# Dense layers: the two sums of a group in the two halves of TensorE's columns, and the matrix stored by load chunks

### What does this kernel compute?

```python
for i in range(N_LAYERS):                       # 3
    msg = x[src] * edge_atten
    agg = segment_sum(msg, dst, num_segments=n)
    h = agg + x
    h = h @ W1[i] + b1[i]
    mu, var = mean(h, axis=0), var(h, axis=0)
    h = relu((h - mu) * rsqrt(var + BN_EPS) * gamma[i] + beta[i])
    x = relu(h @ W2[i] + b2[i])
```

### What does the change do?

In `dense_layers` the second sum moves from partitions 0 to 63 to partitions 64 to 127 of its PSUM bank, and both sums are 448 columns wide in place of 512 and 384. The order of the products stays: first sum, second sum, for each source tile. The identity products that add `h` become 14 of 64 columns. In `scatter_rows` the stores are laid out so that a chunk is one piece of DRAM, contiguous in each partition; each store is split in two, one for each tile of the pair, and SyncE's loop is unrolled.

```diff
-        self.at = dram("at", [NTP, 2, P, NT, CAP])
+        self.at = dram("at", [NBLK + 1, CHUNKS, P, 2 * NB, CHI, CAP])
...
-                        a.wait_ge(stored[half], j * 16)
+                        a.wait_ge(stored[half], j * 32)
...
-            def store(j, k):
+            for j in range(PAIRS):
                 for half in range(2):
                     sp.wait_ge(evacuated, (j * 2 + half + 1) * PU + LEAD)
-                    sp.dma_start(c.at[bass.ds(j * 2, 2), half:half + 1].rearrange("b h p n t -> p (b h) (n t)"),
-                                 stag[half][:, :, :, :].rearrange("p b n t -> p b (n t)")).then_inc(stored[half], 16)
-
-            each_pair(sp, store)
+                    for b in range(2):
+                        group, place = (2 * j + b) // NB, (2 * j + b) % NB
+                        sp.dma_start(c.at[group, :, :, place * 2 + half].rearrange("h p n t -> p h (n t)"),
+                                     stag[half][:, b, :, :].rearrange("p (h n) t -> p h (n t)", h=CHUNKS))\
+                            .then_inc(stored[half], 16)
...
-        chunk = [sb(f"chunk{k}", [P, NB, 2, CHI, CAP]) for k in range(RING)]
+        chunk = [sb(f"chunk{k}", [P, 2 * NB, CHI, CAP]) for k in range(RING)]
...
-        ps_sum = [(c.psP[0:F, 2 * r, 0:4 * P], c.psP[0:F, 2 * r + 1, 0:3 * P]) for r in range(2)]
+        ps_sum = [(c.psP[0:F, 2 * r, 0:SC], c.psP[F:P, 2 * r + 1, 0:SC]) for r in range(2)]
...
-                sp.dma_start(chunk[n % RING][:, :, :, :, :].rearrange("p b h n t -> p (b h) (n t)"),
-                             c.at[g * NB:(g + 1) * NB, :, :, h * CHI:(h + 1) * CHI, :]
-                             .rearrange("b h p n t -> p (b h) (n t)")).then_inc(loaded[n % RING], 16)
+                sp.dma_start(chunk[n % RING][:, :, :, :], c.at[g, h]).then_inc(loaded[n % RING], 16)
...
-                            pe.matmul(ps_sum[n % 2][0], c.h[:, s, :], chunk[m % RING][:, 0:4, :, q, :],
+                            pe.matmul(ps_sum[n % 2][0], c.h[:, s, :], chunk[m % RING][:, 0:NB, q, :],
                                       start=(s == 0), stop=False, skip_group_check=True)
-                            mm = pe.matmul(ps_sum[n % 2][1], c.h[:, s, :], chunk[m % RING][:, 4:NB, :, q, :],
+                            mm = pe.matmul(ps_sum[n % 2][1], c.h[:, s, :], chunk[m % RING][:, NB:2 * NB, q, :],
                                            start=(s == 0), stop=False, skip_group_check=True)
...
-                    for t in range(NB):
-                        mm = pe.matmul(ps_sum[n % 2][t // 4][:, t % 4 * P:(t % 4 + 1) * P], c.h[:, i * NB + t, :],
-                                       c.ident[:, :], start=False, stop=(t in (3, NB - 1)), skip_group_check=True)
+                    for t in range(2 * NB):
+                        w, rows = t // NB, slice(t % 2 * F, (t % 2 + 1) * F)
+                        mm = pe.matmul(ps_sum[n % 2][w][:, t % NB * F:(t % NB + 1) * F], c.h[:, i * NB + t // 2, :],
+                                       c.ident[:, rows], start=False, stop=(t % NB == NB - 1),
+                                       skip_group_check=True)
...
-                    a.copy(sums[n % 2][:, 0:4 * P], ps_sum[n % 2][0])
-                    a.copy(sums[n % 2][:, 4 * P:BN], ps_sum[n % 2][1]).then_inc(copied, 1)
+                    a.copy(sums[n % 2][:, 0:SC], ps_sum[n % 2][0])
+                    a.copy(sums[n % 2][:, SC:BN], ps_sum[n % 2][1]).then_inc(copied, 1)
```

More of the change, by code:

```diff
@@ L2337, in _ @@
         def _(sp):
-            def store(j, k):
+            for j in range(PAIRS):
                 for half in range(2):
                     sp.wait_ge(evacuated, (j * 2 + half + 1) * PU + LEAD)
-                    sp.dma_start(c.at[bass.ds(j * 2, 2), half:half + 1].rearrange("b h p n t -> p (b h) (n t)"),
-                                 stag[half][:, :, :, :].rearrange("p b n t -> p b (n t)")).then_inc(stored[half], 16)
-            each_pair(sp, store)
+                    for b in range(2):
[3 more added lines that the diff above has]
+                            .then_inc(stored[half], 16)
             for half in range(2):
-                sp.wait_ge(stored[half], 16 * PAIRS)
+                sp.wait_ge(stored[half], 32 * PAIRS)
     clear(c, sems)
```

### What did one profiled run look like?

The page is one execution under the profiler, slowest core; times in us unless marked ns, Lnnn a source line. Parts: engine busy times, 40 slices in busy tenths (PEclk is TensorE's granted clock), DMA queues, the critical chain, the costliest instruction groups (busy, mean ns, idle before and its releaser), DMA issues. The chain is left out here.

```text
span 13905.3 us, 136987 instructions
## 1 busy us (share of the span) xinstructions
PE 8892.1 (64%) x39626; PEld 5436.1 (39%) x39626; DVE 6205.4 (45%) x9292; ACT 2043.7 (15%) x3450; POOL 7536.8 (54%) x6600
## 2 busy tenths in 40 slices
PE   8994443444443444435887785666666388799999
PEld 4443333333333333333443343333333277734343
DVE  5554555555555555552222222555555488700000
ACT  0000000000000000001111111222222255500000
POOL 0006888888888888884777774777777300000000
PEclk9999999999999999997889986777777698899999
DMA  9004555555555555543444442555555233387876
GB/s 406 5 0 88 91 91 92 90 92 91 90 90 92 92 90 92 91 76 72 104 107 104 107 104 54 144 146 148 148 147 147 64 144 142 139 310 267 293 267 227
DMA packets 1941964, 1787.78 MB, mean 129 GB/s; under 512 B 971911, under 2 KB 1764074, under 8 KB 1914442
## 3 DMA queue, kind: packets, MB, share of 16 engines
q1 hardware_dynamic: 948186, 1257.70, 28.4%
q0 software_dynamic: 386880, 374.80, 16.0%
q10 hardware_dynamic: 606816, 154.16, 4.9%
HBM read 1290.69 MB, written 521.85 MB: 130 GB/s over the span
## 5 line engine op out<-in xcount | busy, mean ns | idle before, releaser
L879 POOL DMA_INDIRECT acc<-edges_to_acc,edges_acc_idx x1576 | 2496.5, 1584 | 486.2 <-issue 480.0
L1035 PE MATMUL psQ<-ident,edges_v_s 128*64 128x128 f32 x1568 | 405.3, 414 | 2828.8 <-issue 2828.8
L893 POOL DMA_INDIRECT edges_rows<-node_table,edges_idx x1568 | 1637.4, 1044 | 481.0 <-issue 454.2
L1743 POOL DMA_INDIRECT edges_rows<-node_table,edges_idx x1568 | 1620.7, 1034 | 492.1 <-issue 468.1
L1345 POOL DMA_INDIRECT edges_rows<-node_table,edges_idx x1568 | 1479.6, 944 | 604.1 <-issue 465.0
L1035 PEld LDWEIGHTS psQ<-ident,edges_v_s 128*64 128x64 f32 x1568 | 210.6, 159 | 3002.6 <-issue 2974.3
L1364 DVE TENSOR_TENSOR_SCAN edges_scn<-edges_flg,edges_scn,psP 64x512 f32<-64x512 bf16 x392 | 498.6, 1272 | 1462.6 <-PE psP L1401 1462.6
L2424 PE MATMUL psP<-dense_chunk,h 128*64 128x512 f32 x2058 | 1056.4, 595 | 31.7 <-DMA dense_chunk<-at 30.2
L2277 PE MATMUL psP<-scatter_hot_w,scatter_oh 128*128 128x98 bf16 x9600 | 913.9, 271 | 216.4 <-DVE scatter_hot_w L2331 216.4
L953 DVE TENSOR_TENSOR edges_act_in<-edges_rows,psP 128x256 f32<-128x256 f32 x392 | 165.0, 421 | 1849.7 <-DMA edges_rows<-node_table,edges_idx 1849.7
L2277 PEld LDWEIGHTS psP<-scatter_hot_w,scatter_oh 128*128 128x128 bf16 x9600 | 867.1, 118 | 261.5 <-issue 251.3
(11 more groups left out here) (275 smaller groups left out, 14627.8 us busy)
## 6 DMA issues: line engine op xcount, KB each, us to landing
dense_chunk<-at SPq DMA_DIRECT2D x147, 3136.0 KB, 10.8
edges_drow<-spread SPq DMA_DIRECT2D x784, 256.0 KB, 4.4
at<-scatter_stag SPq DMA_DIRECT2D x50, 3136.0 KB, 9.1
scans<-edges_outr ACTq DMA_DIRECT2D x294, 512.0 KB, 5.9
spread<-prepare_zeros SPq DMA_DIRECT2D x98, 1024.0 KB, 16.4
edges_srow<-src_rows SPq DMA_DIRECT2D x392, 256.0 KB, 3.6
edges_flg<-flags SPq DMA_DIRECT2D x784, 128.0 KB, 3.7
edges_rows<-node_table,edges_idx POOLq DMA_INDIRECT x4704
```

The costliest lines, as they stand in the source:

```text
L879: g.indirect_dma_start(c.acc[t][:, :], bass.IndirectOffsetOnAxis(ap=acc_idx[r][:, t:t + 1], axis=0), to_acc[r][:, t, :], None, compute_op= ...
L893: g.indirect_dma_start(rows[u][:, t, :], None, c.table[:, :], bass.IndirectOffsetOnAxis(ap=idx[k][:, col:col + 1], axis=0))\
L1035: mm = pe.transpose(ps_t[r][:, t * P:(t + 1) * P], v_s[r][:, t, :], c.ident[:, :])
L1743: g.indirect_dma_start(rows[u][:, t, :], None, c.table[:, :], bass.IndirectOffsetOnAxis(ap=idx[k][:, col:col + 1], axis=0))\
```

### How long did it take before?

| | |
|---|---|
| time, median of 3 runs | 13925.37 us (13915.72 to 13930.27) |
| the profiled execution's own time | 13906.89 us |
| its span | 13905.3 us |
| mean granted TensorE clock | 0.911 |
| PE / DVE / ACT / POOL busy | 64% / 45% / 15% / 54% |
| products into the two sums (L2424, L2426) | 1056.4 + 834.3 us, 2058 instructions each |
| loads of chunks (L2388) | x147, 3136.0 KB each, median 10.8 us from issue to landing |
| stores of the matrix (L2342) | x50, 3136.0 KB each, median 9.1 us from issue to landing |

### What happened to the run time?

Run time went down by 3.9%.

The kernel took 13381.06 us (13367.89 to 13387.86) after the change and 13925.77 us before it, four runs each: a ratio of 0.9611, 95% interval 0.9599 to 0.9623, 544.7 us less. The profiled execution has a span of 13373.6 us and a mean granted clock of 0.903 of full speed.

What follows compares the result with a forecast made beforehand. TensorE bounds the dense stage before, the loads after: first load at 12166.6, 1180 to 1239 us of loads, 5 for a chunk, 51 behind it, span end 13400 to 13460, some 20 more for timed runs: 13445 us, range 13380 to 13620.

Steps and rivals of the forecast that it cites:

- TensorE bounds the stage before, and faster loads alone would not show: Dense stage before the change: TensorE busy without a gap, 1.505 us a pair, 10.5 us a chunk; loads wait for it.
- The second product streams while the first still does; a pair costs half: Products into the two sums: in different column halves they overlap; at full overlap 0.75 us a pair, 5.3 us a chunk.
- The loads then bound it: Dense stage after the change: with full overlap of the products, the loads of 3.21 MB chunks set the time.
- The loads run at 381 to 400 GB/s, 147 of them in 1180 to 1239 us: Chunk loads: 1239 us at the saturated 381 GB/s, 1180 us if 25 KB pieces lift that to some 400.
- The queue hardly rests between layers: Layer ends: four buffers refill while the second products run, so no pause of the loads was counted.
- One chunk and then 51 us after the last: End of the dense stage: after the loads one chunk, 5 us, then the unchanged stretch behind the last chunk, 51 us.
- The timed runs lie some 20 us above the span: From profile to timing: some 20 us added to a span ending at 13400 to 13460, giving 13445 us.
- Half the overlap would still be enough, under 1.15 us a pair: Product pairs: partial overlap would suffice, since TensorE only has to stay under 1.15 us a pair.
- The stores in small pieces are off the path, the added identity products cost a few us: Stores: two issued 19.5 us apart, each landing in 9.1, so off the path; 14 identity products for 7: a few us.
- A clock that falls to half while TensorE waits would give back part: TensorE's clock in the dense stage: halving during waits for loads would leave about 13600 us; no separate chance given.

### Why was the prediction nearly right, and where it missed?

The main cause of the gain: two products that write to different halves of TensorE's columns run at the same time, so a pair takes 0.75 us in place of 1.505, and a chunk 5.3 in place of 10.5. That takes TensorE off the path inside a layer and leaves the loads, 7.5 us a chunk, as the bound of the dense stage. With the halves alone the kernel took 13519 us, 406 less than before; with the chunk layout alone 13925 us, no change; with both 13381 us. With three sevenths of the products left out beside both it took 13382 us: TensorE no longer sets the time.

Point by point:

- *TensorE bounds the stage before, and faster loads alone would not show.* Right: with the layout alone, a steady 100 us held 100 us of products.
- *The second product streams while the first still does; a pair costs half.* Right, with 0.75 us as forecast: the passes start 0.01 us apart. The Trainium skill (page "TensorE: Matmul & The Clock Gate", section "Part 3: Packing small matmuls") says that products whose outputs lie in different column groups run concurrently in one array, and measures a factor of 2.38 for three tiles of 32 columns; this trace agrees, with a factor of 2.0 for two tiles of 64 columns in f32.
- *The loads then bound it.* Right: the DMA share in a steady stretch is 1.00, and TensorE waits 200.8 us for loads, where it waited 30.2 before.
- *The loads run at 381 to 400 GB/s, 147 of them in 1180 to 1239 us.* This term was mis-sized: they ran at 429 GB/s, 1100 us for 472 MB. The 381 GB/s was the rate of 1.8 KB pieces, and it held exactly where they were kept: 381 with the old layout and the two halves. The lift from pieces of 25 KB was guessed at 5% and was 13%. Padding the buffers so that the pieces became small again, with DRAM still contiguous, brought 387 GB/s and 13502 us.
- *The queue hardly rests between layers.* Wrong: at the two layer ends two loads land 24.6 and 26.0 us apart in place of 7.5, which makes 17.1 and 18.5 us of rest, 36 in all. Four buffers hold 30 us of loads at 7.5 us each; from there no load may start until the next layer has eaten a chunk, and the wait outlasts them: between the layers the statistics and the products with W2 take 31.5 us, most of it at a granted clock of 0.50, the lower of the two levels, and the chunk behind them 5.3. The faster the loads, the longer the rest: with the old layout and the two halves, at 381 GB/s, it was 14 and 17 us.
- *One chunk and then 51 us after the last.* Right: the identity products behind the last chunk start at 13322.2, and 13373.6 - 13322.2 is 51.4 us.
- *The timed runs lie some 20 us above the span.* Wrong: an execution's own time lies 1.6 us above its span, before and after (13906.89 and 13905.3; 13375.18 and 13373.6). Of the 20 us, 18.5 were the distance of one execution from the median of its runs, which was 6 us after the change.
- *Half the overlap would still be enough, under 1.15 us a pair.* Not at the measured rate. A load takes 7.5 us, 1.07 us a pair, and the products with W1 and the identity products need time beside the pairs. With seven products of one sum before seven of the other a pair took 1.09 us, and the kernel took 13519 us in place of 13381: TensorE was busy for the whole of a steady 100 us.
- *The stores in small pieces are off the path, the added identity products cost a few us.* Right for the stores: with the layout alone the kernel took 13925 us, as before. The identity products cost nothing rather than a few us: twice as many, half as wide, they took 33.9 us of TensorE in place of 35.5.
- *A clock that falls to half while TensorE waits would give back part.* It didn't: the granted clock in a steady 100 us was 0.95, and with three sevenths of the products left out it was 0.84 and the kernel took the same time.

The sum, put right: first load 12173.8 (forecast 12166.6), 1100 us of loads, 36 us of rest at two layer ends, 5 us for the last chunk, 51 us behind it. That makes 13366, and the span is 13373.6; about 8 us are not accounted for, of which the first load's 10.1 us to landing, 2.6 more than its share of the stream, is one part. The forecast of 13445 us was 64 us too high; the rate took 80 to 139 us off, the rests gave 36 back. The range held the time by 1 us at its lower end, and two of the four runs lie below it. That was luck: without the rests, which the forecast put at nothing, the faster loads would have taken the time out of the range.

### What carries over to other kernels?

Where TensorE is full with products of 64 stationary columns, put two independent sums on partitions 0 to 63 and 64 to 127 and issue them in turn: here it doubled the rate of the products, and with seven products of one sum issued before seven of the other a chunk took 7.6 us in place of 5.3, and 10.5 before. Before pricing the gain, work out the next bound from the row where it already ran saturated, and note for which piece size that row stands: 1.8 KB a piece gave 381 to 387 GB/s, 25 KB gave 429. A layout that makes loads faster is worth nothing until they are the bound, and 138 us here once they were; a ring that was deep enough for slow loads is then the place to look at pauses. A deeper ring was not tried here.

### What did the runs show of the hardware?

- TensorE starts passes of one column half ahead of passes of the other half that stand before them in the program: with seven products (14 passes) of each sum issued together, four passes of one sum ran beside four of the other at each change, and 14 passes took 3.82 us, against 5.25 at 0.375 us each.
- Weight loads of the two halves also overlap: two of 0.14 us start 0.01 us apart.
- One core reads 429 GB/s from DRAM into its buffers with one piece of 25 KB a partition. The Trainium skill (page "DMA: Bandwidth & Descriptors", section "Where 436 GB/s comes from") gives 435 GB/s as the ceiling of the SBUF ports, and as the bound of loads from DRAM about 358 GB/s, half of what two cores have together. This core, the only one at work, ran well above the second figure, near the first.
- With small pieces the DMA share reads 1.05 to 1.06 at 381 to 387 GB/s, with large ones 1.00 at 429: a share at or above 1 says that the queue is saturated, and not that it moves all it could.
